# Four graph layers on one core: one block behind the build, another order inside a build slot, eight attention panels for nine

## The chip, the core and the metric

The kernel runs on one NeuronCore of a Trainium2 chip. Its engines are PE (TensorE: matmuls, and PEld for the weight loads beside them), DVE (VectorE), ACT (ScalarE), POOL (GpSimd) and SP (SyncE, which here only issues transfers); each runs its own instructions in order and waits for the others by semaphores. The metric is the device time of one launch in microseconds (us), the median of several runs.

## The reference, cut to what matters

3125 nodes with 64 features, 103125 edges sorted by destination (`dst`), four layers with a residual and a layer norm each.

```
msg = relu(x[src] + edge_attr);  out = relu(((1 + eps) * x + segment_sum(msg, dst)) @ W.T + b)       # layer 0
x = layernorm(x + out)
scores = clip(sum(qk[dst] * qk[src]) / 8, -5, 5)                                                      # layer 1
out = segment_sum(softmax_by_dst(scores) * v[src], dst) @ o_w.T + o_b;  h = layernorm(out + x) * g + b
x = layernorm(x + h)
for _ in range(2): h = segment_sum((h * norm)[src] * w, dst) * norm                                   # layer 2
x = layernorm(x + mean(x, h_1, h_2))
low, high = relu(.) + mean_dst(relu(.)), relu(.) - mean_dst(relu(.));  identity = relu(.)             # layer 3
x = layernorm(x + 3 * sum(softmax(sigmoid(logits) @ W_att.T / 3) * (low, high, identity)))
```

## The kernel before

**The plan.** The graph is turned into two dense matrices over (source, destination), made of one-hot matmuls on the fly: the edge counts (kept on the core as `adj`, one byte per pair) and the edge weights in two halves (sent to HBM, since they don't fit). Layer 1 is then dense attention over all pairs, masked by the counts; layer 2 is two dense products with the weights; layer 3 is one dense product with the counts. An input that breaks the plan's limits takes a general path, edge by edge. A `flag` made during the setup says which path holds, and `when(engine, USUAL)` or `when(engine, GENERAL)` makes each engine load the flag and jump over the other path's code. These inputs take the usual path.

**The build.** One loop (`act_build`, `pe_build`, `dve_build`, ...), written out for 199 slots `u`. The first 176 slots each handle one unit: half of a group `g = u // 2` of destinations.
- POOL gathers rows of `x` by the edges' sources with indirect DMAs (L328, nine per group) for layer 0.
- DVE makes the one-hots of unit u + 2 (`make`, L1485 to L1498); before slot 126 the lower half's one-hots times the weights are ACT's (`times_lo`, L1221).
- PE multiplies them into counts (L1335) and weights (L1352). ACT copies the counts into `adj` (L1211) and the weights' upper half out (`w_out`, L1215); DVE subtracts for the lower half (`lower`, L1505); SP stores both.
- In even slots DVE adds the gathered rows to the edge features (`add_rows`, L1517), ACT takes the relu (L1230), PE sums by destination (L1363), ACT takes the sums (L1238).

**Attention in the build.** As soon as the nodes of a *panel* of 128-node chunks have left layer 0, they are prepared in four slots: slot AT: DVE `residual`, ACT `root`; AT + 1: DVE `normalize`, PE `turn` (L1389), ACT `take_turned` (L1269); AT + 2: PE queries (L1396), ACT `upper_qk` (L1277, L1278), DVE `lower_qk` (L1563, L1565); AT + 3: PE values (L1402), DVE `take_values` (L1571). Then come attention *steps* of at most 512 columns, one or two per slot: PE scores (L1415 and L1418 or L1422) in slot u, ACT `clamp` (L1246) and `exponential` (L1257) or, in the last slots, DVE `clip` (L1579) and ACT (L1253); one slot later DVE `pick` (L1588) masks by counts, and PE `total` (L1433) sums into a *run* of steps with the same destinations; two slots later, where a run ends, DVE `add_run` (L1598, L1600) adds it to `agg`. There are nine panels, which begin at slots 33, 63, 93, 121, 143, 157, 171, 179 and 181; 161 steps; 42 runs. Slots 176 to 198 hold attention alone.

**What sets the order.** Every engine's order inside a slot is written out by hand:

```
for u in range(SLOTS):            # ACT
    times_lo(u + 2); clamp; exponential; take(u)     # take: counts (L1211), then upper half (L1215)
    relu / take_sums; root; take_turned; upper_qk
for u in range(SLOTS):            # DVE
    make(u + 2); normalize; add_run; pick; take_values; clip; residual
    lower(u); add_rows; destinations; add_sums; lower_qk
```

**Behind the build** stand about twenty blocks. Between two blocks all engines meet at a barrier. In the order of time: nine block changes for layer 1's general path (memsets, an edge pass, clearing of semaphores, projections, attention); the layer-1 block (PE L1984, DVE L1993 to L2013, ACT `upper_halves` L1964, DVE `lower_halves` L1969); a general edge pass, a clear, and `dense_weighted` d2 (PE L1717: 11 blocks of 50 matmuls, each on a 3.6 MB block of weights that SP loads, L1670, into one of two buffers; ACT L1703); the h1 block (PE L2054, DVE L2072, L2073, L1969); again edge pass and clear, then d3; the layer-3 block (PE L2054, L2139, L2142, DVE L2166, L2160, ACT L2185, L2193); edge pass, clear, `dense_neighbours` (ACT L1747, DVE L1764, PE L1788, POOL L1735); and the end block (PE L2047, DVE from L2229 on). The barrier between blocks is inferred in the rows by releasers such as `PEq L763`.

## Time and profile before

| what | us |
|---|---|
| median of 3 runs | 1697.78 (1696.63 to 1700.47) |
| the profiled execution, its own time | 1698.59 |
| its span, first to last instruction | 1696.6 |
| PE / DVE / POOL / ACT busy | 1167.3 / 987.1 / 883.2 / 801.6 |
| mean granted TensorE clock | 0.848 of full speed |

By the windows the profiled execution falls into these stages: the setup and the build up to 1197.3; nothing on any computing engine until 1215.0; layer 1's end to 1260.5; the first weighted pass from 1264.3 to 1374.8; 1375.3 to 1390.2 between the passes; the second pass from 1394.4 to 1507.0; layer 3's own part to 1560.5; the last aggregation from 1565.1 to 1645.4; the end. No engine is busy all the time in any of them, so what matters is read from what waits last in each stage.

### The profile page before, as it was taken

Reading aid. Unit: us, or ns where it says so; the run is one execution under the profiler, and the core shown is the slowest. Engines: PE = TensorE matmul, PEld = TensorE weight load, DVE = VectorE, ACT = ScalarE, POOL = GpSimd, SP = SyncE. Lnnn points to the kernel's source line nnn. Section 1 sums busy time; section 2 is a strip of 40 time slices with the busy share of each in tenths; the row PEclk is TensorE's granted clock in tenths of the full one; section 3 lists DMA queues with packets and bytes.
Section 4 is the critical chain, followed back from the end, with each engine's and each line's share of the span. In section 5 each row is a group of like instructions: output and inputs, shape, how many; then the busy total and the mean of one; then the engine's idle time right before and its main releaser. Section 6 shows DMA issues by size and latency. Waiting matters only on the chain. (4 is left out here: it accounts for less than half of the span.)

```text
span 1696.6 us, 24065 instructions
## 1 busy us (share of the span) xinstructions
PE 1167.3 (69%) x7928; PEld 793.8 (47%) x7929; DVE 987.1 (58%) x2048; ACT 801.6 (47%) x1924; POOL 883.2 (52%) x841
## 2 busy tenths in 40 slices
PE   2566667566776667777887888888417757757970
PEld 1455454444544554454554555645314445536330
DVE  5876666655666566675888787877360010033448
ACT  0566556655676557776655555566100000003650
POOL 6777777777777777777777777720200010010000
PEclk8699878977889779996999999999658988875995
DMA  4343333333333333333333233220218868820000
GB/s 88 79 103 102 92 97 80 96 92 84 79 90 96 87 79 94 82 97 80 79 96 97 78 78 79 76 61 1 90 73 362 349 262 345 351 87 1 1 0 19
DMA packets 158904, 181.80 MB, mean 107 GB/s; under 512 B 128772, under 2 KB 131187, under 8 KB 155956
## 3 DMA queue, kind: packets, MB, share of 16 engines
q1 hardware_dynamic: 130066, 151.51, 27.5%
q0 software_dynamic: 26464, 28.43, 7.2%
q8 instruction: 69, 1.13, 0.3%
q10 hardware_dynamic: 2242, 0.21, 0.1%
q14 instruction: 63, 0.52, 0.1%
HBM read 138.27 MB, written 41.81 MB: 106 GB/s over the span
## 5 line engine op out<-in xcount | busy, mean ns | idle before, releaser
L328 POOL DMA_INDIRECT rows_b<-in_x,src_idx x806 | 835.1, 1036 | 254.1 <-issue 245.3
L1352 PE MATMUL ps<-hot_key,hot_p 128*128 128x225 f16 x2112 | 312.1, 313 | 0.0
L1221 ACT ACTIVATE hot_p<-hot_p,w_lo 128x128 f16<-128x128 f16 x768 | 238.2, 388 | 104.8 <-DVE hot_p L1485 104.6
L1352 PEld LDWEIGHTS ps<-hot_key,hot_p 128*128 128x128 f16 x2112 | 239.6, 115 | 59.3 <-issue 11.8
L1717 PE MATMUL ps<-wm,nodes 128*128 128x288 f16 x1100 | 172.4, 325 | 101.6 <-PEq L763 51.7
L1335 PE MATMUL ps<-hot_key,hot_p 128*128 128x225 f16 x1056 | 169.8, 310 | 103.4 <-ACT arena L1211 95.8
L1505 DVE TENSOR_TENSOR w_out<-ps,w_out 128x450 f16<-128x450 f32 x176 | 110.0, 625 | 223.0 <-ACT w_out L1215 222.9
L1433 PE MATMUL ps<-sc,v_one 128*65 128x512 f32 (+4 forms) x444 | 159.6, 484 | 82.4 <-DVE sc L1588 63.1
L1335 PEld LDWEIGHTS ps<-hot_key,hot_p 128*128 128x128 f16 x1056 | 110.4, 111 | 188.8 <-issue 166.6
L1717 PEld LDWEIGHTS ps<-wm,nodes 128*128 128x128 f16 x1100 | 116.4, 107 | 157.2 <-DMA wm<-weight_matrix 55.3
L1490 DVE TENSOR_TENSOR hot_key<-iota_key,key_two 128x678 f16<-128x678 f16 x352 | 180.7, 513 | 12.1
L1363 PE MATMUL ps<-msg_b,hot_dst 128*16 128x66 f32 x1612 | 116.9, 230 | 55.0 <-DVE agg L1526 54.5
L1246 ACT ACTIVATE sc<-ps,five 128x512 f32<-128x512 f32 (+2 forms) x141 | 89.5, 656 | 106.3 <-PE ps L1418 66.0
L1363 PEld LDWEIGHTS ps<-msg_b,hot_dst 128*16 128x16 f32 x1612 | 101.2, 101 | 79.0 <-ACT msg_b L1231 67.8
L1230 ACT ACTIVATE msg_b<-attr_b 128x576 f32<-128x576 f32 x90 | 61.5, 683 | 160.9 <-DVE attr_b L1517 160.9
L1703 ACT ACTIVATE agg<-ps 128x288 f32<-128x288 f32 x22 | 9.0, 411 | 227.9 <-PE ps L1717 227.9
L1433 PEld LDWEIGHTS ps<-sc,v_one 128*65 128x65 f32 x444 | 50.4, 141 | 126.7 <-issue 119.2
L1215 ACT CAST w_out<-ps 128x450 f16<-128x450 f32 x176 | 93.8, 533 | 27.1 <-PE ps L1352 27.0
L1588 DVE SCALAR_TENSOR_TENSOR sc<-sc,arena 128x512 f32<-128x512 f32 (+2 forms) x161 | 103.5, 667 | 3.4 <-ACT sc L1257 0.6
L1494 DVE TENSOR_TENSOR hot_p<-hot_p,hi_two 128x768 f16<-128x768 f16 x176 | 100.8, 573 | 6.1
L1485 DVE TENSOR_TENSOR hot_p<-iota_p,p_two 128x768 f16<-128x768 f16 x176 | 96.5, 548 | 0.3 <-issue 0.2
L1257 ACT ACTIVATE sc<-sc,five 128x512 f32<-128x512 f32 (+2 forms) x141 | 94.7, 695 | 2.4
(260 smaller groups left out, 1364.4 us busy)
## 6 DMA issues: line engine op xcount, KB each, us to landing
wm<-weight_matrix SPq DMA_DIRECT2D x22, 3600.0 KB, 12.2
weight_matrix<-w_out SPq DMA_DIRECT2D x88, 450.0 KB, 3.1
attr_b<-in_edge_attr SPq DMA_DIRECT2D x89, 288.0 KB
rows_b<-in_x,src_idx POOLq DMA_INDIRECT x806
...
```

The lines of the kernel that those rows point to most:

```text
L328: pool.indirect_dma_start(rows_b[:, g % RB, j, :], None, ins["x"], bass.IndirectOffsetOnAxis(ap=src_idx[:, t:t + 1], axis=0)).then_inc(gat ...
L1221: last = nc.scalar.activation(hot_p[:, u % HOT, 2, j, :], hot_p[:, u % HOT, 0, j, :], ACT.Copy, scale=w_lo[:, u * UT + j:u * UT + j + 1])
L1335: mm = pe.matmul(into, lhsT=hot_p[:, u % HOT, 0, i * BT + j, :], rhs=cols, start=(j == 0), stop=(j == BT - 1))
L1352: mm = pe.matmul(into, lhsT=hot_p[:, u % HOT, part, i * BT + j, :], rhs=cols, start=(j == 0 and part == 1), stop=(j == BT - 1 and part == 2))
L1363: mm = pe.matmul(ps_sums[:, j // SG, :], lhsT=hot_dst[:, g % 2, j, :], rhs=msg_b[:, g % 2, j, :], start=(j == 0), stop=(j % SG == SG - 1 o ...
L1433: mm = pe.matmul(sums_bank(s.run)[:, 0:s.w], lhsT=v_one[:, s.c + i, :], rhs=sc[:, n % SR, i * s.w:(i + 1) * s.w], start=(s.first and i == ...
L1485: dve.tensor_tensor(split(hot_p[:, s, 0, :, :]), over_tiles(iota_p, UT, P), pairs(p_two, 0, UT, P), ALU.is_equal).then_inc(equal, 1)
L1490: dve.tensor_tensor(split(hot_key[:, s, i * BT:(i + 1) * BT, :]), over_tiles(iota_key, BT, KPAD), pairs(key_two, i * BT, BT, KPAD), ALU.is ...
L1494: dve.tensor_tensor(split(hot_p[:, s, 1, :, :]), split(hot_p[:, s, 0, :, :]), pairs(hi_two, 0, UT, P), ALU.mult).then_inc(parts_in, 1)
L1505: dve.tensor_tensor(w_out[:, g % 2, h, 1, :, :], ps_weight[h], w_out[:, g % 2, h, 0, :, :], ALU.subtract).then_inc(lo_out, 1)
L1588: dve.scalar_tensor_tensor(probs, probs, math.exp(-CLIP), adj[:, s.c:s.c + s.m, s.d:s.d + s.w], ALU.max, ALU.mult).then_inc(picked, 1)
L1717: mm = pe.matmul(ps_w[b % 2].rearrange("p (u n) -> p u n", n=UW), lhsT=nodes16[:, c, :], rhs=wm[:, k, :, h, c, :], start=(c == 0 and h == ...
```

## The change

The change does three things.

1. **Panels.** The last two panels, chunks 23 and 24, become one of two chunks. It begins at slot 181; panels 7 and 8 began at 179 and 181. Its steps against its own nodes are 192 columns wide and two chunks deep. There are now 164 steps (161), 35 runs (42) and 200 slots (199).
2. **Order inside a slot.** On ACT the counts are taken between `clamp` and `exponential`, `upper_qk` goes ahead of the upper weights, `take_turned` ahead of the relu, and `times_lo` to the end of the slot (ahead of `root` alone). On DVE `take_values` goes ahead of `add_run` and `pick`, and `lower_qk` from the slot's end to ahead of `residual` and `lower`. On PE `turn` goes ahead of `sums`, which never fall in the same slot.
3. **One block behind the build.** The general passes become `Part`s, run inside `when(GENERAL)` with a meeting of their own; the usual path has no barriers there, and its order is kept by semaphores (`halves_in`, `taken_out`, `own_in`, `hi_in`, `lo_in`). What went with it: SP loads both first weight blocks at the block's start (the second one waited for d2's block before), since the layer norm's square has a buffer of its own (`y3`) in place of a part of `wm`; SP clears 37 semaphores in the same block while the others go on to `build_cleared` (before 58, in the first block behind the build, with barriers around); the adds of `o_b`, `ln_b` (L2029) and x + h_1 (L2086) move from POOL to DVE; POOL's clears of `agg` (L1974) stay in the general path alone; POOL's product for the third logit (L1735) starts as soon as `low` is complete instead of in the next block; its reduction (L1772) moves from the end of `dense_neighbours` to the end part's start.

The diff, cut to its core:

```diff
 CLIP = 5.0
-PANELS = ((0, 4), (4, 8), (8, 12), (12, 16), (16, 19), (19, 21), (21, 23), (23, 24), (24, 25))
-
-LH_AT = (0, 512, 0, 512, 0, 512, 768, 384, 0)
-LH_AFTER = (-1, -1, 0, 1, 2, 3, 3, 2, 4)
+PANELS = ((0, 4), (4, 8), (8, 12), (12, 16), (16, 19), (19, 21), (21, 23), (23, 25))
+
+LH_AT = (0, 512, 0, 512, 0, 512, 768, 0)
+LH_AFTER = (-1, -1, 0, 1, 2, 3, 3, 4)
 LH_COLS = 1024
 PANEL_MAX = max(c1 - c0 for c0, c1 in PANELS)
-LAST_W = 64
-assert PANELS[-1] == (CHUNKS - 1, CHUNKS) and LAST_NODES <= LAST_W
+LAST_W = P + 64
+assert PANELS[-1] == (CHUNKS - 2, CHUNKS) and P + LAST_NODES <= LAST_W
...
+        Part = namedtuple("Part", "sp act pool pe dve")
+        met, meetings = sem("general_met"), {}
...
+        def meet(eng):
+            meetings[eng.engine] = 5 + (meetings[eng.engine] if eng.engine in meetings else 0)
+            eng.drain()
+            eng.sem_inc(met, 1)
+            eng.wait_ge(met, meetings[eng.engine])
...
                         g = u // 2
-                        if u + 2 < LATE:
-                            times_lo(u + 2)
                         for n in begun(u):
                             if n not in BY_DVE:
                                 clamp(n)
+                        if u < UNITS:
+                            take_counts(u)
                         for n in begun(u):
                             exponential(n)
+                        for p in panels_at(u, 2):
+                            upper_qk(p)
                         if u < UNITS:
-                            take(u)
+                            take_upper(u)
+                        for p in panels_at(u, 1):
+                            take_turned(p)
                         if u % 2 == 0 and g < NG:
                             relu(g)
                         if u % 2 == 1 and g < NG:
                             take_sums(g)
+                        if u + 2 < LATE:
+                            times_lo(u + 2)
                         for p in panels_at(u, 0):
                             root(p)
...
                             weights(u)
+                        for p in panels_at(u, 1):
+                            turn(p)
                         if u % 2 == 1 and g < NG:
                             sums(g)
-                        for p in panels_at(u, 1):
-                            turn(p)
...
                             make(u + 2)
                         for p in panels_at(u, 1):
                             normalize(p)
+                        for p in panels_at(u, 3):
+                            take_values(p)
                         for n in begun(u - 2):
                             if STEPS[n].last:
                                 add_run(STEPS[n].run)
                         for n in begun(u - 1):
                             pick(n)
-                        for p in panels_at(u, 3):
-                            take_values(p)
                         for n in begun(u):
                             if n in BY_DVE:
                                 clip(n)
+                        for p in panels_at(u, 2):
+                            lower_qk(p)
                         for p in panels_at(u, 0):
                             residual(p)
                         if u < UNITS:
...
                             add_sums(g - 1, bases_of(g - 1))
-                        for p in panels_at(u, 2):
-                            lower_qk(p)
                     dve.wait_ge(added, len(RUNS))
...
-        def dense_weighted(name, passes):
...
-            with nc.Block() as block:
-                @block.sync
-                def _(sp):
-                    with when(sp, USUAL):
-                        if passes == 0:
-                            load_weights(sp, passes, 1)
-                        for b in range(2, NWB):
-                            sp.wait_ge(mm_done, b - 1)
-                            load_weights(sp, passes, b)
...
+            dve.tensor_tensor(h01[:, :, :], x[:, :, :], over_chunks(rows[:, R_OB, :]), ALU.add).then_inc(biased, 1)
+            dve.tensor_tensor(y2[:, :, :], x[:, :, :], over_chunks(rows[:, R_LNB, :]), ALU.add).then_inc(biased, 1)
...
+        def weighted_pe(pe, passes):
+            pe.wait_ge(halves_in, passes + 1)
+            for b in range(NWB):
...
+        def h1_dve(dve, link):
...
+            dve.wait_ge(h1_in, 1)
+            lower_halves(dve, hi1_in)
+            dve.wait_ge(halves_in, 2)
+            dve.tensor_tensor(h01[:, :, :], x[:, :, :], y[:, :, :], ALU.add).then_inc(h01_in, 1)
...
+        def l3_pool(pool):
+            pool.wait_ge(turned3, 1)
+            pool.memset(x_t[D:D + 1, :], 1.0).then_inc(ones3_in, 1)
+
+            pool.wait_ge(own_in, OWN_BANKS)
+            pool.tensor_tensor(y2[:, :, :], low[:, 2, :, :], over_chunks(rows[:, R_ATT + 2, :]), ALU.mult
+                               ).then_inc(logit_in, 1)
...
+        def neighbours_pe(pe):
+            pe.sem_inc(neigh_done, CR)
+            pe.wait_ge(own_in, OWN_BANKS)
+            pe.wait_ge(hi_in, BANKS)
+            pe.wait_ge(lo_in, BANKS)
...
+                with when(sp, GENERAL):
+                    for done in to_clear:
+                        sp.sem_clear(done)
+                    for part in general_l1:
+                        part.sp(sp)
+                        meet(sp)
+                with when(sp, USUAL):
+                    load_weights(sp, 0, 0)
+                    load_weights(sp, 0, 1)
+                for done in build_sems:
+                    sp.sem_clear(done)
+                sp.sem_inc(build_cleared, 1)
+                with when(sp, GENERAL):
+                    write_table(sp, h0_in, 1, h0_table, y2[:, :, :], h0_written)
+                    meet(sp)
+                    for part in general_d2:
...
+                with when(pe, GENERAL):
+                    for part in general_l1:
+                        part.pe(pe)
+                        meet(pe)
+                l1_pe(pe)
+                pe.wait_ge(build_cleared, 1)
+                with when(pe, GENERAL):
+                    meet(pe)
+                    for part in general_d2:
+                        part.pe(pe)
+                        meet(pe)
```

ACT, the slots in which panel 3 is turned and then projected (slots 122 and 123), before, from the relu of slot 122 on; `x_tp` is the turned panel, `qk_hl` and `qk_lh` are the queries' halves, `arena` holds `adj`:

```order
L1230 ACTIVATE msg_b<-attr_b 128x9x64 [waits b_sums_mm,b_summed]
L1231 COPY msg_b<-weight 128x9
L1269 COPY x_tp<-ps 64x512 [waits p_v_mm,p_turn_mm]
L1221 ACTIVATE hot_p<-hot_p,w_lo 128x128 [waits b_equal]
L1221 ACTIVATE hot_p<-hot_p,w_lo 128x128 x5
L1211 CAST arena<-ps 128x25x18 [waits b_counts_mm]
L1215 CAST w_out<-ps 128x450 [waits b_weights_mm]
L1238 COPY by_dst<-ps 16x198 [waits b_agg_mm,b_sums_mm]
L1277 CAST qk_hl<-ps 64x512 [waits a_scored,p_qk_mm]
L1278 CAST qk_lh<-ps 64x512
L1221 ACTIVATE hot_p<-hot_p,w_lo 128x128 [waits b_equal]
```

The same slots of the changed kernel, from the turned panel on:

```order
L1262 COPY x_tp<-ps 64x512 [waits p_v_mm,p_turn_mm]
L1223 ACTIVATE msg_b<-attr_b 128x9x64 [waits b_sums_mm,b_summed]
L1224 COPY msg_b<-weight 128x9
L1214 ACTIVATE hot_p<-hot_p,w_lo 128x128 [waits b_equal]
L1214 ACTIVATE hot_p<-hot_p,w_lo 128x128 x5
L1200 CAST arena<-ps 128x25x18 [waits b_counts_mm]
L1270 CAST qk_hl<-ps 64x512 [waits a_scored,p_qk_mm]
L1271 CAST qk_lh<-ps 64x512
L1208 CAST w_out<-ps 128x450 [waits b_weights_mm]
L1231 COPY by_dst<-ps 16x198 [waits b_agg_mm,b_sums_mm]
L1214 ACTIVATE hot_p<-hot_p,w_lo 128x128 [waits b_equal]
L1214 ACTIVATE hot_p<-hot_p,w_lo 128x128 x5
```

`x_tp` now comes before the relu (that waits for the gathered rows), the queries before the weights' upper half, and the one-hots (`hot_p`) at the slots' ends.

DVE, slots 159 and 160, in which panel 5's queries and values are taken, before (from slot 159's picks on):

```order
L1588 SCALAR_TENSOR_TENSOR sc<-sc,arena 128x384 [waits b_counts_taken,a_exped]
L1505 TENSOR_TENSOR w_out<-ps,w_out 128x450 [waits b_hi_out]
L1563 TENSOR_TENSOR qk_hl<-ps,qk_lh 64x256 [waits p_qk_hi]
L1565 TENSOR_TENSOR qk_lh<-ps,qk_hl 64x256
L1485 TENSOR_TENSOR hot_p<-iota_p,p_two 128x768
L1490 TENSOR_TENSOR hot_key<-iota_key,key_two 128x678 [waits b_equal]
L1490 TENSOR_TENSOR hot_key<-iota_key,key_two 128x678 [waits b_keys_in]
L1494 TENSOR_TENSOR hot_p<-hot_p,hi_two 128x768 [waits b_keys_in]
L1498 TENSOR_TENSOR hot_p<-hot_p,w_lo 128x768 [waits b_parts_in]
L1588 SCALAR_TENSOR_TENSOR sc<-sc,arena 128x384 [waits b_counts_taken,a_exped,b_lo_late_in]
L1588 SCALAR_TENSOR_TENSOR sc<-sc,arena 128x384 [waits b_counts_taken,a_exped]
L1571 COPY v_one<-ps 128x2x64 [waits p_v_mm]
L1505 TENSOR_TENSOR w_out<-ps,w_out 128x450 [waits b_hi_out]
```

and in the changed kernel:

```order
L1583 SCALAR_TENSOR_TENSOR sc<-sc,arena 128x384 [waits b_counts_taken,a_exped]
L1558 TENSOR_TENSOR qk_hl<-ps,qk_lh 64x256 [waits p_qk_hi]
L1560 TENSOR_TENSOR qk_lh<-ps,qk_hl 64x256
L1500 TENSOR_TENSOR w_out<-ps,w_out 128x450 [waits b_hi_out]
L1480 TENSOR_TENSOR hot_p<-iota_p,p_two 128x768
L1485 TENSOR_TENSOR hot_key<-iota_key,key_two 128x678 [waits b_equal]
L1485 TENSOR_TENSOR hot_key<-iota_key,key_two 128x678 [waits b_keys_in]
L1489 TENSOR_TENSOR hot_p<-hot_p,hi_two 128x768 [waits b_keys_in]
L1493 TENSOR_TENSOR hot_p<-hot_p,w_lo 128x768 [waits b_parts_in]
L1566 COPY v_one<-ps 128x2x64 [waits p_v_mm,b_lo_late_in]
L1583 SCALAR_TENSOR_TENSOR sc<-sc,arena 128x384 [waits b_counts_taken,a_exped] x2
L1500 TENSOR_TENSOR w_out<-ps,w_out 128x450 [waits b_hi_out]
```

The queries now stand ahead of the lower half (L1505 before, L1500 after), the values ahead of the picks.

PE, from the end of the first weighted pass to the code of the next general edge pass, before:

```order
L1717 MATMUL ps<-wm,nodes 128x288 x49
L1709 UNCONDITIONAL_BRANCH
L2063 UNCONDITIONAL_BRANCH [waits barrier_Pool_Activation_PE_DVE_SP_release]
L2054 MATMUL ps<-ident,agg 128x64 x25
L2062 UNCONDITIONAL_BRANCH
L857 UNCONDITIONAL_BRANCH [waits barrier_Pool_Activation_PE_DVE_SP_release]
L302 TENSOR_LOAD flag
L302 ISA x2
L302 COMPARE_AND_BRANCH
L874 UNCONDITIONAL_BRANCH
```

and in the changed kernel, where semaphores of the build are used again and show under their old names:

```order
L1909 MATMUL ps<-wm,nodes 128x288 x49
L2288 UNCONDITIONAL_BRANCH
L302 TENSOR_LOAD flag
L302 ISA x2
L302 COMPARE_AND_BRANCH
L1931 UNCONDITIONAL_BRANCH [waits b_by_dst_in]
L1934 MATMUL ps<-ident,agg 128x64 x25
L302 TENSOR_LOAD flag
L302 ISA x2
L302 COMPARE_AND_BRANCH
L877 UNCONDITIONAL_BRANCH [waits general_met]
```

The two waits for a barrier are gone; the test of the flag (the load, the compare and the branch) now stands on both sides of the matmuls.

## Rows read from the trace of the kernel before

**Rows 1.** Windows view: busy us (and instructions) of PE, PEld, DVE, ACT, POOL; granted clock, DMA.

```profile
570.00:590.00 20.00, 14.29 (x93) 10.44 (x91) 10.94 (x24) 9.74 (x28) 15.43 (x16) 0.73 0.41 102
...
1110.00:1130.00 20.00, 18.65 (x140) 11.64 (x139) 12.57 (x29) 14.21 (x29) 6.59 (x7) 1.00 0.30 82
```

**Rows 2.** Page part 5: gathers and ACT's one-hots; busy, mean ns, idle before, releaser.

```profile
L328 POOL DMA_INDIRECT rows_b<-in_x,src_idx x806 | 835.1, 1036 | 254.1 <-issue 245.3
...
L1221 ACT ACTIVATE hot_p<-hot_p,w_lo 128x128 f16<-128x128 f16 x768 | 238.2, 388 | 104.8 <-DVE hot_p L1485 104.6
```

**Rows 3.** Timeline, DVE's L1517: start, duration, [idle before <- releaser], early and at the end.

```profile
576.68 0.76 DVE L1517 TENSOR_TENSOR attr_b<-attr_b,rows_b 128x576 f32<-128x576 f32 x1 [1.82 <-DMA rows_b<-in_x,src_idx]
...
1134.76 0.48 DVE L1517 TENSOR_TENSOR attr_b<-attr_b,rows_b 128x320 f32<-128x320 f32 x1
```

**Rows 4.** Timeline, PE while panel 3 is prepared.

```profile
785.77 2.07 PE L1396 MATMUL ps<-x_tp,w_qk 65*128 65x512 f32 x2 [2.11 <-ACT x_tp L1269]
...
798.05 0.58 PE L1415 MATMUL ps<-qk_hl 128*128 128x512 f16 x1 [1.94 <-DVE v_one L1571]
```

**Rows 5.** Timeline, DVE and PE while panel 5 is prepared.

```profile
1027.45 0.28 DVE L1571 COPY v_one<-ps 128x128 f32<-128x128 f32 x1
...
1027.88 0.46 PE L1415 MATMUL ps<-qk_hl 128*128 128x384 f16 x1 [2.97 <-DVE v_one L1571]
...
1031.82 0.63 DVE L1505 TENSOR_TENSOR w_out<-ps,w_out 128x450 f16<-128x450 f32 x1 [4.09 <-ACT w_out L1215]
```

**Rows 6.** Timeline, DVE after the last one-hots: slots 179, 185, 191 to 192, 194 to 195.

```profile
1137.88 0.68 DVE L1579 TENSOR_SCALAR sc<-ps 128x512 f32<-128x512 f32 x1
...
1162.94 0.69 DVE L1579 TENSOR_SCALAR sc<-ps 128x512 f32<-128x512 f32 x1 [0.30 <-PE ps L1422]
...
1179.99 0.69 DVE L1579 TENSOR_SCALAR sc<-ps 128x512 f32<-128x512 f32 x1 [0.30 <-PE ps L1422]
...
1182.60 0.69 DVE L1579 TENSOR_SCALAR sc<-ps 128x512 f32<-128x512 f32 x1 [0.28 <-PE ps L1422]
...
1189.47 0.68 DVE L1579 TENSOR_SCALAR sc<-ps 128x512 f32<-128x512 f32 x1
...
1192.79 0.68 DVE L1579 TENSOR_SCALAR sc<-ps 128x512 f32<-128x512 f32 x1
```

**Rows 7.** Timeline, PE and DVE at the start of the layer-1 block.

```profile
1215.05 10.90 PE L1984 MATMUL ps<-o_t,agg 65*128 65x65 f32 x50 [17.98 <-PEq L763]
...
1215.05 3.67 DVE L1993 TENSOR_SCALAR stat<-degs 128x25 f32<-128x25 f32 x1 [17.72 <-PEq L763]
```

**Rows 8.** Windows view, four of the microseconds of L1984.

```profile
1216.00:1220.00 4.00, 4.00 (x21) 4.00 (x20) 3.12 (x3) 0.64 (x3) 3.92 (x2) 0.50 0.94 346
```

**Rows 9.** Timeline, from layer 1 into the first weighted pass.

```profile
1258.71 1.83 DVE L1969 TENSOR_TENSOR nodes<-y,nodes 128x1600 f16<-128x1600 f32 x1 [1.66 <-ACT nodes L1964]
...
1264.30 9.41 PE L1717 MATMUL ps<-wm,nodes 128*128 128x288 f16 x50 [38.34 <-PEq L763]
```

**Rows 10.** Timeline, between the two weighted passes.

```profile
1375.26 5.77 PE L2054 MATMUL ps<-ident,agg 128*128 128x64 f32 x50 [0.92 <-PEq L1684]
...
1386.41 3.80 DVE L1969 TENSOR_TENSOR nodes<-y,nodes 128x1600 f16<-128x1600 f32 x1 [1.67 <-ACT nodes L1964]
...
1394.37 13.83 PE L1717 MATMUL ps<-wm,nodes 128*128 128x288 f16 x85 [13.35 <-PEq L763]
```

**Rows 11.** Timeline, after the second weighted pass and into the last aggregation.

```profile
1507.49 5.77 PE L2054 MATMUL ps<-ident,agg 128*128 128x64 f32 x50 [0.92 <-PEq L1684]
...
1559.61 0.89 DVE L2160 TENSOR_TENSOR table_lo<-table,nodes 128x512 f16<-128x512 f32 x2
...
1563.45 3.56 POOL L1735 TENSOR_TENSOR y<-low,rows 128x1600 f32<-128x1600 f32 x1 [47.19 <-SPq L1731]
...
1567.35 0.61 PE L1788 MATMUL ps<-cf,nodes 128*128 128x512 f16 x1 [1.19 <-DVE cf L1764]
```

**Rows 12.** Timeline, the end block's first work on PE.

```profile
1646.88 2.92 PE L2047 MATMUL ps<-ident,agg 128*128 128x128 f32 x25 [1.74 <-PEq L1731]
```

1424 lines of the change are left out of this document (713 added, 711 removed).

## Prediction

> **What bounds the kernel now.** I read the busy times by window first, because the stages have different limits, then in each stage the timeline rows with the longest waits.
>
> In the first half of the build the gathers set the pace. In a window near 570 POOL is busy for 15.43 of 20 us with 16 gathers, while PE, DVE and ACT have a quarter to a half of their time free [rows 1]; the idle time between gathers is put down to issue, 245.3 us over the program [rows 2], so POOL waits for nobody. DVE waits 1.82 us for the gathered rows there [rows 3]. Nothing that DVE, ACT or PE does faster in this half can move the end. Later this turns around: in the window from 1110 POOL has but seven gathers, 6.59 us of work, and with the 0.3 us between two (245.3 / 806) they end near 1118.7, while the last `add_rows` begins at 1134.76 [rows 1 to 3]. The engines are 16 us behind POOL by then. What they lose in the later slots is on the path, and about 14 us can be won there before POOL bounds again: the 16 less some 2 for which even an engine that keeps up waits for rows (1.82 above).
>
> The places where they lose it are the panels' preparations. For panel 3, PE waits 2.11 us for `x_tp`, which ACT copies behind the relu, that needs DVE's sum of the gathered rows; the queries then stand on ACT behind the upper weights, and the steps wait again, 1.94 us, for the values [rows 4]. For panel 5, PE waits 2.97 us for values that DVE copies at 1027.45, behind both picks, and DVE then waits 4.09 us for the upper half of weights that PE could not start [rows 5].
>
> Behind the build nothing runs from 1215.05 - 17.72 = 1197.33 on for 17.72 us [rows 7]: nine block changes, near 2 us each. After that every barrier between blocks shows as a gap with no work in it.
>
> **The change, the build.**
> - *Order, slots before 120.* Earlier counts and one-hots at the slot's end move work under the gathers' pace: 0 (0 to 0).
> - *Panel 3 (slots 121 to 124, 12 us after which the lag behind the gathers grows).* `x_tp` no longer waits behind the relu: most of 2.11 goes. The queries come ahead of the upper weights, and the values ahead of the picks: of 1.94, what the picks take goes, some 1.4. With one more of the same kind for `lower_qk`, that stood last on DVE: 2.1 + 1.4 + 1.0 = 4.5 (3 to 6; the two waits of [rows 4] are 4.05).
> - *Panels 4 and 5.* Of the 2.97 us for the values the picks' time leaves, and what `lower_qk` waited behind `lower`; 4.09 on `lower` is the same loss seen from DVE, not another. I take 2.8 for panel 5 (2.2 to 3.4) and, by the same pattern, 2.3 for panel 4 (1.7 to 2.9). Panel 6 has no more to give than 1; I take 0.4. Sum of panels 3 to 6: 10.0 (5 to 13, under the cap of 14).
> - *One-hots last on ACT.* They are needed by PE two slots later, so a whole slot of slack is left; 0. The price without it stands with the rivals.
> - *Merged panel.* From slot 179 to 185 takes 1162.94 - 1137.88 = 25.06 us for six slots [rows 6]. A slot with no run to add takes 1182.60 - 1179.99 = 2.61; six are 15.7. So two preparations cost 9.4; one goes: 4.7. The steps: a slot that adds two runs takes 1192.79 - 1189.47 = 3.32 [rows 6]. There are seven runs fewer, and each single-chunk step no longer ends one; against it stands one slot more. I expect the slots of full-width pairs at about 2.85 (one run each, between 2.61 and 3.32), and the diagonal slots, with 384 columns per step for 512, at 2.25 (1.95, in proportion to the columns, to 2.61). From slot 185 to the end before: 1197.33 - 1162.94 = 34.4; after: 2.6 + 5 x 2.85 + 6 x 2.25 + 4.5 = 34.9. So the steps give nothing, within -3.5 and +5, and the panel -4 in all (-8 to +1).
>
> Build: -14 (-4 to -20).
>
> **The change, behind the build.**
> - *Nine block changes become one and one jump.* 17.72 us [rows 7] are 1.97 each with a test of the flag and a clear or a skip; a change with no test between the first pass and L2054 is inside a gap of 0.92 that also holds ACT's last copy, so about 0.5. I take 0.5 + 2.0 = 2.5 for what stays: -15.2 (-13.5 to -16).
> - *L1984 at the higher clock.* It runs at a granted clock of 0.50, the lower of the two levels, through a full window [rows 8], after 17.7 idle us. Starting 2.5 us after the build's last totals it may keep 1.00 for a part. If the 10.90 us all ran at 1.00 they would be 5.45. PE is then wide of filling its array (65 rows and columns), and the window shows that being busy for 4.00 of 4.00 us with this work doesn't raise the clock. I take 1 (0 to 2.5).
> - *POOL's adds move to DVE.* Three of some 1.8 us (L1969, of the same size, takes 1.83 [rows 9]); two lie under L1984, one under d3. 0, and no more blocking (below). If L1984 ran in 5.45, the two would still be hidden (3.6 + 0.7).
> - *Layer 1 to d2.* L1969 ends at 1258.71 + 1.83 = 1260.54, L1717 begins at 1264.30 [rows 9]: 3.76 of block changes. PE's tests of the flag now fall while it waits for `halves_in`: -3.6.
> - *d2 with both blocks loaded.* d2 takes from 1264.30 to about 1374.3, 110.0; d3, which already had both, from 1394.37 to about 1506.6, 112.2 [rows 9 to 11]. An early second block doesn't speed a pass whose third load can't be issued until the first block is used. I take +1 (-0.7 to +2.2).
> - *d2 and d3 to L2054.* 0.92 each [rows 10, 11], with ACT's last copy in it. The barrier goes, but the flag is now tested ahead of L2054. -0.1 each (-0.4 to +0.4).
> - *h1 block.* L1969 took 3.80 beside POOL's add and 1.83 without it [rows 9, 10]: -1.97. From its end at 1390.21 to 1394.37 are 4.16 of block changes: -4.1. Together -6.1.
> - *Layer 3 to the last aggregation.* Now: the last halves end at 1560.50, PE is in its stride at 1567.35, after POOL's product (3.56 us from 1563.45) has let DVE's cast go [rows 11]. After: POOL's product starts when `low` is complete, about 1559.8 on this clock, and ends at 1563.4; it can hold DVE's last subtraction and first casts. PE's second chunk is then at about 1564.6: -2.8 (-1.3; -5.9 if POOL held nothing). The Trainium skill ("SBUF — State Buffer", "SBUF: two separate sides") says that the port pair shared by GpSimd and VectorE is an exclusive lock, held for a whole instruction, against DVE operations with two SBUF inputs. By that rule, the last subtraction waits here for POOL's whole product; L1969 above agrees with it.
> - *End.* PE waits 1.74 ahead of L2047 [rows 12], with ACT's copy in it; the barrier and L1772 go: -1.35.
>
> Sum: -15.2 - 1 - 3.6 + 1 - 0.2 - 6.1 - 2.8 - 1.35 = -29.3 (-24 to -34).
>
> All: 1698.59 - 14 - 29.3 = 1655.3 on the profiled execution's own time; it stands 0.8 above the median, so 1654.5 for a median. I say 1655.
>
> **Rivals.**
> 1. *The new order in the build gives nothing* since another wait takes each place (the values wait for PE's projection anyway, the upper weights for `upper_qk`): 1698.6 - 29.3 = 1669.3; with the merged panel's 4 us 1665. For: PE waits at four places of a panel, and only the last of them is read off. Against: the picks ahead of L1571 are plain to see. 0.2.
> 2. *A jump over a general part costs what the block changes did.* The 17.72 us would then be time of reading the flag and fetching code behind far branches, not of barriers, and the general part that is jumped is as long as before, so that length would have to set the price. Gone would be only L1969's 1.97, L1984's 1 and the build's 14, with 1 lost: 1698.6 - 16 = 1683. Against: nine jumps become one, and if each costs the same, eight of the nine shares still go. The Trainium skill ("Runtime: NRT & Kernel Launch", "Instruction fetch mechanics") has it that a taken branch to a target outside the fetched pages must wait for a fetch. One such wait per jump is in my 2.5; nothing in the rows separates it from the barrier. 0.08.
> 3. *Slower: the one-hots come late.* ACT's six one-hot products take 238.2 / 128 = 1.86 us a unit [rows 2]. If PE's weights waited for them wherever attention already fills the slots before 126 (slots 66 to 77 and 96 to 119, 36 of them), it would add to each. The kernel turns slower from 43 / 36 = 1.2 us a slot on; all of 1.86 is 67 us: 1655 + 67 = 1722. Against: ACT has half its time free there (9.74 busy of 20 [rows 1]) and a slot of slack. 0.03, with 0.02 for a time within 0.2%.
> 4. *More than forecast* (the end of the build bound by POOL alone, L1984 at full clock, POOL holding nothing): 1655 - 6 - 2.5 - 3 = 1643 and below. 0.07.
>
> **How the numbers follow.** The forecast, 1643 to 1661, has 0.6; the first rival 0.2, the second 0.08, the fourth 0.07, the third 0.03, and 0.02 for no change. The range takes in the forecast, most of the first rival and the upper part of the fourth: 1641 to 1670. About 0.2% (3.4 us) is what a measurement can tell from no change. Faster 0.95, within it 0.02, slower 0.03.
>
> **What the profile after would show.** Build right: the last `add_run` at about 1183 for 1197.1; the last `add_rows` under 1125; in panel 5's slots no wait over 1.5 us for `v_one`. Merged panel: slots 179 to 185 in about 20 us. Behind the build: PE's first out-projection 2 to 3 us after the last `add_run`; under 0.3 us between the last subtraction of halves and L1909 at both passes; both subtractions at 1.83. POOL's product and DVE's last subtraction should overlap, with the latter near 3 us. I am wrong if over 6 us stay between the build and the out-projection (rival 2), if PE's weights wait for ACT's `hot_p` (rival 3), or if the last `add_rows` stays at 1133 or later (rival 1).

## The result, and the profile after

| | before | changed |
|---|---|---|
| median of 4 runs | 1697.2 us (1694.96 to 1700.47) | 1636.72 us (1631.81 to 1640.49) |
| ratio, 95% interval | | 0.964 (0.9607 to 0.9674) |
| profiled execution's span | 1696.6 | 1632.4 |

The kernel is 60 us faster, where 43 were predicted, and the time lies below the range. A later comparison of the same two kernels gave 0.9675 (0.9626 to 0.9724). The changed kernel's ten runs have a mean of 1635.3, and the differences of means to the kernel before are 61.0 and 55.0 (standard error 2.4 each): 58 us, of which 15 had not been predicted. One slow run of the kernel before, of 2161 us, is left out of every mean below. Single runs of either kernel differ by 10 to 20 us, so a sum read from one pair of traces has to be split into the change's part and the run's.

The stages, from the two traces (starts and ends of the named rows; differences in brackets):

| stage | before | changed |
|---|---|---|
| build, up to the last `add_run` | 1197.3 | 1176.0 (-21.3) |
| gap ahead of the out-projection | 17.7 | 4.7 (-13.0) |
| layer 1's end, to the subtraction of halves | 45.5 | 45.5 |
| gap ahead of the first weighted pass | 3.8 | 0.1 (-3.7) |
| first weighted pass, to the products by node | 111.0 | 111.6 (+0.6) |
| from there to the next subtraction, and the gap behind it | 15.0 + 4.2 | 13.0 + 0.1 (-6.1) |
| second weighted pass | 113.1 | 107.1 (-6.0) |
| layer 3, norm | 26.6 | 26.4 |
| layer 3, projections | 26.4 | 16.2 (-10.2) |
| to PE's second chunk of the last aggregation | 6.9 | 3.8 (-3.1) |
| the last aggregation, to L2047 (L2113 after) | 79.5 | 78.1 (-1.4) |

**The build.** The timeline of the changed kernel, with DVE's last `add_rows` (L1512; [rows 3]), PE's first scores behind panel 5's values and DVE's subtraction after them ([rows 5]):

```profile
1010.36 0.29 DVE L1566 COPY v_one<-ps 128x128 f32<-128x128 f32 x1
...
1010.79 0.32 PE L1410 MATMUL ps<-qk_hl 128*128 128x384 f16 x1 [1.73 <-DVE v_one L1566]
...
1013.79 0.63 DVE L1500 TENSOR_TENSOR w_out<-ps,w_out 128x450 f16<-128x450 f32 x1 [2.21 <-ACT w_out L1208]
...
1121.35 0.49 DVE L1512 TENSOR_TENSOR attr_b<-attr_b,rows_b 128x320 f32<-128x320 f32 x1 [1.85 <-DMA rows_b<-in_x,src_idx]
```

The wait for the values fell from 2.97 to 1.73 (the forecast had none over 1.5), that for the upper half from 4.09 to 2.21. The last `add_rows` now waits for its rows: the gathers set the pace to the end, and no time of DVE, ACT or PE is left to win ahead of it. POOL's last gathers stand in this timeline of POOL:

```profile
1114.18 2.21 POOL L328 DMA_INDIRECT rows_b<-in_x,src_idx  x1 [0.30 <-issue]
...
1117.94 1.78 POOL L328 DMA_INDIRECT rows_b<-in_x,src_idx  x1 [0.30 <-issue]
```

They end at 1119.72, 1.63 us ahead of `add_rows`. I call this distance the lag; it was 1134.76 - 1118.42 = 16.34 before. Followed along the build, from the same two kinds of rows (a group's ninth gather and its `add_rows`):

| group | lag before | lag changed |
|---|---|---|
| 61, ahead of panel 3 | 4.6 | 2.0 |
| 64, behind it | 15.9 | 10.1 |
| 71, ahead of panel 4 | 7.8 | 3.6 |
| 75, behind it | 16.8 | 8.5 |
| 79, ahead of panel 5 | 16.3 | 5.5 |
| 83, behind it | 24.3 | 10.1 |
| 89, the last | 16.3 | 1.6 |

Each preparation costs less (11.3, 9.0 and 8.0 us of lag before; 8.1, 5.0 and 4.6 now), and between panels the engines catch up as long as there is a lag. Over the whole build 14.7 us of lag are gone, which is what the forecast took for its cap of 14.

**The end of the attention.** DVE's timeline, slots 185, 192 and 193, and the last sum ([rows 6]):

```profile
1145.63 0.69 DVE L1574 TENSOR_SCALAR sc<-ps 128x512 f32<-128x512 f32 x1 [0.15 <-PE ps L1417]
...
1162.96 0.55 DVE L1574 TENSOR_SCALAR sc<-ps 128x384 f32<-128x384 f32 x1
...
1165.00 0.55 DVE L1574 TENSOR_SCALAR sc<-ps 128x384 f32<-128x384 f32 x1
...
1175.65 0.35 DVE L1593 COPY agg<-ps 65x192 f32<-65x192 f32 x1 [1.07 <-PE ps L1428]
```

Slot 179 starts at 1124.85, so the six slots with the preparation take 20.8 us (25.1 before); from slot 185 to the end are 30.4 (34.4 before). Slots of full-width pairs take 2.58, those of the diagonal 1.94 to 2.04.

**Behind the build.** The timeline of PE, DVE and POOL ([rows 7, 9 to 12]):

```profile
1180.73 10.93 PE L1849 MATMUL ps<-o_t,agg 65*128 65x65 f32 x50 [5.12 <-issue]
...
1224.41 1.82 DVE L1859 TENSOR_TENSOR nodes<-y,nodes 128x1600 f16<-128x1600 f32 x1 [1.66 <-ACT nodes L1855]
1226.29 15.27 PE L1909 MATMUL ps<-wm,nodes 128*128 128x288 f16 x100 [34.63 <-DVE nodes L1859]
...
1337.89 5.79 PE L1934 MATMUL ps<-ident,agg 128*128 128x64 f32 x50 [0.73 <-ACT agg L1917]
...
1349.07 1.82 DVE L1859 TENSOR_TENSOR nodes<-y,nodes 128x1600 f16<-128x1600 f32 x1 [1.66 <-ACT nodes L1855]
...
1350.95 14.45 PE L1909 MATMUL ps<-wm,nodes 128*128 128x288 f16 x100 [7.26 <-DVE nodes L1859]
...
1499.87 0.88 DVE L2013 TENSOR_TENSOR table_lo<-table,nodes 128x512 f16<-128x512 f32 x2
...
1500.06 4.11 POOL L2053 TENSOR_TENSOR y<-low,rows 128x1600 f32<-128x1600 f32 x1 [33.34 <-ACT low L2037]
...
1504.51 0.61 PE L2100 MATMUL ps<-cf,nodes 128*128 128x512 f16 x1 [0.90 <-DVE cf L2078]
...
1582.58 2.95 PE L2113 MATMUL ps<-ident,agg 128*128 128x128 f32 x25 [0.58 <-ACT agg L2067]
```

Where a barrier stood, PE now begins 0.06 us after the subtraction, twice. Both subtractions take 1.82.

**Two stages that nothing in the change explains.** The windows view of layer 3's projections, of the changed kernel (columns as in [rows 1]):

```profile
1490.00:1494.00 4.00, 4.00 (x32) 4.00 (x31) 3.06 (x10) 2.78 (x6) 0.00 (x0) 1.00 0.00 0
```

and of the kernel before:

```profile
1543.00:1547.00 4.00, 4.00 (x17) 4.00 (x16) 1.72 (x5) 1.42 (x3) 0.00 (x0) 0.50 0.00 0
```

PE is busy all the time in both, with the same matmuls; the granted clock is the higher level (2.4 GHz) in one and the lower (1.2 GHz) in the other, and twice as many fit. The second weighted pass waits for its weights ahead of most blocks in either trace. Both had to be tested for chance.

### The profile page after: what moved, and what is told of

Same layout as the page of the kernel before. It is cut to its first block and busy times, and to the rows that moved or that the text cites. A ratio compares the mean times of both kernels' runs of the same rounds, so it can differ in the third digit from the quotient of the medians.

```text
span 1632.4 us, 23553 instructions
## 1 busy us (share of the span) xinstructions
PE 1146.2 (70%) x7830; PEld 789.0 (48%) x7831; DVE 983.9 (60%) x2035; ACT 782.5 (48%) x1922; POOL 864.8 (53%) x835
## 5 line engine op out<-in xcount | busy, mean ns | idle before, releaser
L1347 PE MATMUL ps<-hot_key,hot_p 128*128 128x225 f16 x2112 | 294.3, 301 | 0.0
L1347 PEld LDWEIGHTS ps<-hot_key,hot_p 128*128 128x128 f16 x2112 | 230.7, 111 | 50.6 <-issue 7.3
L1358 PE MATMUL ps<-msg_b,hot_dst 128*16 128x66 f32 x1612 | 132.6, 247 | 130.4 <-DVE agg L1521 128.8
L1428 PE MATMUL ps<-sc,v_one 128*65 128x512 f32 (+4 forms) x396 | 165.5, 538 | 79.8 <-DVE sc L1583 58.1
L1500 DVE TENSOR_TENSOR w_out<-ps,w_out 128x450 f16<-128x450 f32 x176 | 109.8, 624 | 134.9 <-ACT w_out L1208 133.9
L1358 PEld LDWEIGHTS ps<-msg_b,hot_dst 128*16 128x16 f32 x1612 | 115.4, 109 | 154.1 <-ACT msg_b L1224 145.7
L1330 PE MATMUL ps<-hot_key,hot_p 128*128 128x225 f16 x1056 | 173.9, 315 | 22.2 <-ACT arena L1200 14.2
L1330 PEld LDWEIGHTS ps<-hot_key,hot_p 128*128 128x128 f16 x1056 | 115.6, 114 | 100.7 <-issue 59.0
L1512 DVE TENSOR_TENSOR attr_b<-attr_b,rows_b 128x576 f32<-128x576 f32 x90 | 67.8, 753 | 106.0 <-DMA rows_b<-in_x,src_idx 106.0
```

Source lines behind the costliest of these rows:

```text
L1330: mm = pe.matmul(into, lhsT=hot_p[:, u % HOT, 0, i * BT + j, :], rhs=cols, start=(j == 0), stop=(j == BT - 1))
L1347: mm = pe.matmul(into, lhsT=hot_p[:, u % HOT, part, i * BT + j, :], rhs=cols, start=(j == 0 and part == 1), stop=(j == BT - 1 and part == 2))
L1358: mm = pe.matmul(ps_sums[:, j // SG, :], lhsT=hot_dst[:, g % 2, j, :], rhs=msg_b[:, g % 2, j, :], start=(j == 0), stop=(j % SG == SG - 1 o ...
L1428: mm = pe.matmul(sums_bank(s.run)[:, 0:s.w], lhsT=v_one[:, s.c + i, :], rhs=sc[:, n % SR, i * s.w:(i + 1) * s.w], start=(s.first and i == ...
L1500: dve.tensor_tensor(w_out[:, g % 2, h, 1, :, :], ps_weight[h], w_out[:, g % 2, h, 0, :, :], ALU.subtract).then_inc(lo_out, 1)
```

## The experiments

The account to be tested, called theory A, says: the new order takes away the engines' lag until the gathers bound the build; the merged panel shortens what follows; the single block takes away the gaps; the rest of the 64 us between the two traces is the runs' own variation. The rivals: the gain of the build is the merged panel's, or the one-hots' place alone; the gaps are code fetches, not barriers; the clock of layer 3 is part of the gain.

Differences below are differences of means against the kernel before on the same chip, with the standard error in brackets; ratios carry a 95% interval. A kernel with "one run" was run once: its stages can be read, its time can't be compared to better than the 10 to 20 us between single runs.

### The three parts one by one

**The order alone** (kernel before with the diff's hunks in the loops of ACT and DVE).

```diff
+                        for p in panels_at(u, 2):
+                            upper_qk(p)
                         if u < UNITS:
-                            take(u)
+                            take_upper(u)
...
```

> The kernel before with the new order inside a build slot alone (ACT, DVE, PE); nine panels and the blocks stay. Theory A (the order takes away the engines' lag behind the gathers, and the gathers then set the pace up to the last add_rows): the last add_rows (L1517 of before, 1134.76) comes at 1121 to 1123 with a wait for rows, the last add_run at 1183 to 1186 for 1197.1, the time is 1684 to 1687. Rival B (the build's gain needs the merged panel, or came from it): last add_rows at 1130 or later, time 1692 or more.

Measured: 1675.54 us, ratio 0.9874 (0.9809 to 0.994), difference -19.4 (3.6). Last `add_rows`:

```profile
1114.19 0.49 DVE L1525 TENSOR_TENSOR attr_b<-attr_b,rows_b 128x320 f32<-128x320 f32 x1
```

The last gather ended at 1112.30, so the lag is 1.9; build's end 1174.2. Theory A holds for the lag. The gain is above its figure; in this trace the gathers themselves ended 6 us earlier than in the first trace of the kernel before, and 3 earlier than the mean of the five traces with the old order.

**The merged panel alone.**

```diff
-PANELS = ((0, 4), (4, 8), (8, 12), (12, 16), (16, 19), (19, 21), (21, 23), (23, 24), (24, 25))
+PANELS = ((0, 4), (4, 8), (8, 12), (12, 16), (16, 19), (19, 21), (21, 23), (23, 25))
...
-LAST_W = 64
+LAST_W = P + 64
```

> The kernel before with eight panels for nine alone. Theory A: nothing changes up to the last add_rows (1134 to 1136), and the attention behind it shortens by 7 to 8 us: last add_run near 1190, time about 1690. Rival B: 10 us or more, also ahead of the last add_rows. As predicted (steps give nothing, one preparation goes): 4 us, time 1694.

Measured: 1687.17, ratio 0.9945 (0.9909 to 0.9981), difference -8.7 (2.7). Last `add_rows` at 1132.7, last `add_run` at 1186.5: 53.8 us between them for 62.6. The gain is that of theory A, about twice what was predicted; the lag of the last `add_rows` is still 18.8.

**Both parts of the build, blocks as before.**

> The kernel before with both changes of the build and its blocks behind it as they were. Theory A: the build as in the changed kernel, last add_run at 1176, time 1697 - 21 = 1676; the gap behind the build stays at 17 to 18 us. If the single block changes the build as well (its clears of semaphores, SP's load), the last add_run differs from 1176 by over 3 us.

Measured: 1666.18, ratio 0.9821 (0.9766 to 0.9876), difference -29.1 (2.1); the parts' own add up to 28.1. Build's end 1169.4, gap 17.7. This is 6.6 us from the 1176 of the changed kernel, over the 3 that were to tell whether the single block acts on the build. But the last gather ended 10.3 us earlier here (1109.38 for 1119.72), and the second trace of the changed kernel, below, ends its build at 1166.8; so 3 us were too fine a mark. The runs show no such effect: this kernel's difference and that of the single block add up to the whole. Layer 3's projections took 16.2 here, with all barriers in place.

**The single block alone** (the changed kernel with the old order and nine panels).

> The changed kernel with the old order and the nine panels: the single block alone. By the trace the gaps are worth 13.0 + 3.7 + 4.1 + 2.0 (subtraction beside POOL) + 3.1 + 1.4 + small ones = 28, so 1669. The second weighted pass (5.8 us shorter) and layer 3's projections (10.4 us shorter, at a granted clock of 1.00 for 0.50) are the question: if the single block causes both, 1653 to 1655; if they vary from run to run by themselves, the profile shows either, and the spread of the rounds is over 8 us.

Measured: 1664.41, ratio 0.9805 (0.9751 to 0.986), difference -31.0 (2.3). Gap 4.8, passes 110.3 and 110.9, projections 26.5. The runs spread over 8.2 us. Neither odd stage shows here, so the single block doesn't bring them in every run; whether it makes them more frequent, one trace can't say. 29.1 and 31.0 add up to 60.1; both together gave 61.0 and 55.0.

### Which part of the order

**The one-hots last, in the kernel before.**

```diff
                     for u in range(SLOTS):
                         g = u // 2
-                        if u + 2 < LATE:
-                            times_lo(u + 2)
...
                             take_sums(g)
+                        if u + 2 < LATE:
+                            times_lo(u + 2)
```

> The kernel before with ACT's one-hot products moved to the end of the slot, ahead of root, and nothing else. If the one-hots' place is worth nothing as predicted: build's end at 1195 to 1199, time 1694 to 1698. If it is what takes the engines' lag away in the slots before 126 (lag 9 us behind the gathers in the attention slots near groups 51 to 56 before, 2 us in the changed kernel): lag 2 to 4 us there, and the end 3 to 8 us earlier, since panel 3 starts with less lag; 1689 to 1694.

Measured: 1685.92, ratio 0.9965 (0.9926 to 1.0004), difference -5.8 (2.8). Last `add_rows` and the last gather:

```profile
1117.00 0.48 DVE L1523 TENSOR_TENSOR attr_b<-attr_b,rows_b 128x320 f32<-128x320 f32 x1
```

```profile
1104.37 1.56 POOL L328 DMA_INDIRECT rows_b<-in_x,src_idx  x1 [0.30 <-issue]
```

The lag at the end is 11.1 us (1117.00 - 1105.93), 7 less than the 16 to 20 of the kernels with the old order. In time the interval just includes no change, so the one-hots' own effect rests on the lag of this trace.

**The one-hots first, in the changed kernel.**

> The changed kernel with ACT's one-hot products back at the start of the slot; all else as changed. The lag of the last add_rows behind the last gather is 16 to 20 us in three traces with the old order, 11.1 with the one-hots last alone, 1.6 to 2.3 with the whole new order. If the one-hots' place carries 7 us of its own: lag 7 to 11 us here and about 1641 against 1635 to 1636. If the panels' new places suffice (the lag is gone either way because the gathers catch up with the engines): lag under 4 us, time as the changed kernel.

Measured: 1632.53, ratio 0.9658 (0.9599 to 0.9716), difference -58.7 (2.9), as the changed kernel. Last `add_rows`:

```profile
1116.78 0.48 DVE L1516 TENSOR_TENSOR attr_b<-attr_b,rows_b 128x320 f32<-128x320 f32 x1
```

The last gather ended at 1115.00: lag 1.8. The one-hots' place is worth something only as long as a lag is left. With the turned panels, queries, values and counts at their new places none is left, and it is worth nothing. The two don't add up.

### What the gap behind the build is made of

**General code of layer 1 left out of the changed kernel** (it is not run on these inputs; the test of the flag stays).

```diff
                 with when(pe, GENERAL):
-                    for part in general_l1:
-                        part.pe(pe)
-                        meet(pe)
+                    meet(pe)
```

> The changed kernel with the code of layer 1's general path left out (not run on these inputs): the flag is still tested at the same places, but the jump over the general part is a short one. If fetching code behind the far jump makes the 4.7 us between the build's end and the out-projection: 1.5 to 2.5 us there. If it is the barrier at the build's end and the test of the flag: 4.4 to 4.8.

Measured: 1623.04, one run. Gap 1.5 for 4.7, and the out-projection:

```profile
1163.16 9.17 PE L1849 MATMUL ps<-o_t,agg 65*128 65x65 f32 x50 [1.92 <-issue]
```

The far jump costs 3.2 us, and PE, after a shorter idle stretch, does a part of the out-projection at the higher clock (granted clock 0.77 from 1163 to 1167, 0.50 behind it): layer 1's end takes 43.7 for 45.5.

**General code in seven of the eight blocks between left out of the kernel before, all nine block changes kept** (also not run on these inputs).

> The kernel before, its nine block changes behind the build kept with their tests of the flag, but the general code in seven of the eight blocks between replaced by one instruction for each engine (not run on these inputs); the first block, with the clears of semaphores, stays. If fetching code behind far jumps makes most of the 17.7 us, as the short jump suggested (4.7 us fell to 1.5): 6 to 10 us. If the barriers and the tests make it: 15 to 18 us.

Measured: 1694.89, one run. Gap 13.5 for 17.7: neither 6 to 10 nor 15 to 18. Seven jumps over the general code cost 4.2 together (the gap is 17.7 to 18.1 in the six traces with that code), the barriers, the tests of the flag and the clears of semaphores 13.5.

**The far jump behind layer 1's end.** The usual path gets a copy of layer 1's end ahead of the jump; the jump then falls where each engine waits anyway. PE's part, that of ACT and DVE is the same:

```diff
+                with when(pe, USUAL):
+                    l1_pe(pe)
                 with when(pe, GENERAL):
                     for part in general_l1:
                         part.pe(pe)
                         meet(pe)
-                l1_pe(pe)
+                    l1_pe(pe)
```

> The changed kernel with layer 1's end twice in the code: on the usual path it comes before the far jump over the general part, which PE, ACT and DVE then make while they wait for each other anyway. If the far jump costs 3.2 us and the out-projection 1.7 at the low clock behind it, as in the kernel without the general code: the gap behind the build is 1.5 to 2 us, layer 1's end takes 43.7 for 45.5, and the time is 5 us less, 1630 to 1631. If a jump at the next place costs as much on the path: no change.

Measured: 1629.0, ratio 0.9635 (0.9587 to 0.9683), difference -62.3 (3.1). Gap 1.4, layer 1's end 43.6:

```profile
1166.60 9.04 PE L1849 MATMUL ps<-o_t,agg 65*128 65x65 f32 x50 [1.77 <-PEq L1628]
```

The trace shows the 5.2 us up to the first weighted pass. That pass then took 113.6 for 111.6. From the build's end to the products by node, seven traces with the far jump ahead of layer 1's end take 161.7 us on average and the four without it 158.2, so some 3.6 of the 5.2 arrive there; the pass differs by 3 us from run to run, and whether it gives the rest back for a reason is open. The runs of the changed kernel and of this one overlap.

### POOL's product

**The product in 13 parts,** each as soon as two chunks of `low` are there.

```diff
-            pool.wait_ge(own_in, OWN_BANKS)
-            pool.tensor_tensor(y2[:, :, :], low[:, 2, :, :], over_chunks(rows[:, R_ATT + 2, :]), ALU.mult
-                               ).then_inc(logit_in, 1)
+            for n in range(OWN_BANKS):
+                c0, c1 = n * PER_OWN, min((n + 1) * PER_OWN, CHUNKS)
+                pool.wait_ge(own_in, n + 1)
+                last = pool.tensor_tensor(y2[:, c0:c1, :], low[:, 2, c0:c1, :], att_row[:, c0:c1, :], ALU.mult)
+            last.then_inc(logit_in, 1)
```

> The changed kernel with POOL's product for the third logit in 13 parts, each as soon as its two chunks of low are there, so that POOL is free when layer 3 ends. If POOL's 4.1 us hold DVE's first casts of the last aggregation: PE's second chunk begins 2.4 to 2.8 us after the last subtraction for 3.76. If the tests of the flag on DVE and ACT hold them: still 3.5 to 3.8.

Measured: 1633.92, one run. DVE's casts, the first of which now isn't held, and PE's second chunk:

```profile
1503.60 1.23 DVE L2081 CAST cf<-arena 128x512 f16 x3 [2.19 <-issue]
...
1504.09 0.62 PE L2103 MATMUL ps<-cf,nodes 128*128 128x512 f16 x1
```

The last subtraction ends at 1501.42: 2.67 us for 3.76. POOL's product held the casts for 1.1 us; three casts take 1.23 here and 2.19 beside it.

### The clock in layer 3

**Second traces of both kernels.**

> The changed kernel unchanged, for a second trace and more runs. Theory R (parts of the stages vary from run to run by themselves): layer 3's projections take 16.2 or 26.4 us by the granted clock, the two weighted passes 107 to 112, the build ends within 3 us of 1176, and the runs spread over 8 to 15 us in two groups. Rival (the 10.4 us are the change's): every run within 5 us of 1636 and the projections at 16.2.

Measured: 1635.13, ratio 0.9675 (0.9626 to 0.9724). Projections 26.6 at the lower clock, second pass 107.2, and the build's end at 1166.8, 9 us before the first trace's, because the last gather ended at 1110.4 for 1119.7. The projections in a window of 4 us (columns as in [rows 1]):

```profile
1478.00:1482.00 4.00, 4.00 (x16) 4.00 (x16) 0.86 (x5) 1.49 (x3) 0.00 (x0) 0.50 0.00 0
```

So theory R holds for the projections, which can be slow in the same kernel, and its 3 us for the build were too narrow. The six runs spread over 9.5 us, but not in two groups. The second pass took 107.2 in both traces of the changed kernel and 109.4 to 113.1 in the sixteen others; this stays unexplained.

> The kernel before unchanged, for a second trace. Theory R: build's end within 3 us of 1197.3, the projections at 26.4 or 16.2, the rest within 3 us stage by stage.

Measured: build's end 1192.3 (last gather 1112.6, lag 18.7), projections 26.4, products by node 3.0 us longer at the lower clock. The build's end is 5 us off the first trace's, again over the 3 expected.

**Extra matmuls on PE while DVE does the norm,** in the changed kernel; their results are unused.

```diff
         def l3_pe(pe):
+            for n in range(60):
+                pe.matmul(ps[:, 7 * BANK:8 * BANK].rearrange("p (c d) -> p c d", d=P), lhsT=nodes16[:, 0, :],
+                          rhs=nodes16[:, 0:4, :], start=True, stop=True)
```

> The changed kernel with 60 extra matmuls on PE (nodes16 by itself into an idle bank, results unused) while DVE does layer 3's first norm, so that PE has no idle stretch of 14 us there. If PE's idle time ahead is what lets the granted clock fall in layer 3's projections: they take 16.2 us at a granted clock of 1.00 whatever the run, the median is 3 to 8 us below the changed kernel's 1635 to 1637 and the spread smaller. If the fall comes in the projections themselves, whatever PE did before: 26.5 in some traces still, and no difference in the median.

Measured: 1646.81, ratio 0.9712 (0.967 to 0.9755), difference -50.5 (3.7), where 3 to 8 us less than the changed kernel were expected. It is 7.5 us worse than the changed kernel's 58, with a standard error of 4.1, so this may be chance. The trace is of its fastest run, and has the projections at 16.2.

> The kernel with extra matmuls in layer 3 alone, for a second trace: its first trace lasted 1630.0 us, four of its other runs 1646 to 1652 in all. If the granted clock falls elsewhere instead (the projections, the last aggregation, a weighted pass): a stage 8 to 15 us longer than in the first trace, with the granted clock at 0.50 in it. If it is the gathers: the last one ends 8 us later than 1112.

In this trace, of 1638.7 us, the projections take 26.9, behind 60 extra matmuls and the transposes, all at the higher clock and with no break longer than 1.6 us (windows of 4 us, columns as in [rows 1]):

```profile
1466.00:1470.00 4.00, 4.00 (x20) 1.83 (x19) 3.90 (x4) 0.00 (x0) 0.00 (x0) 1.00 0.01 2
...
1474.00:1478.00 4.00, 2.92 (x25) 2.65 (x25) 2.55 (x8) 2.47 (x7) 0.00 (x0) 1.00 0.00 0
1478.00:1482.00 4.00, 3.17 (x18) 3.20 (x19) 0.34 (x2) 1.67 (x5) 0.00 (x0) 0.84 0.00 0
1482.00:1486.00 4.00, 4.00 (x16) 4.00 (x16) 0.86 (x5) 1.52 (x3) 0.00 (x0) 0.50 0.02 4
```

So the clock falls without the long idle stretch ahead too. Over all traces the projections ran fast in 1 of 7 with barriers and in 8 of 11 without; chance alone would make the two shares so unlike about one time in twenty. Taken at its word, it would make the single block 6 us better on average. The means rather speak against that: what the traces give adds up to 57 us without this stage and to 63 with it, where the runs have 58 (below); with a standard error of some 2 us on either side this does not settle it. What sets the clock there, and whether the barriers have a part in it, stays open.

### The parts together

> The changed kernel with the far jump behind layer 1's end, POOL's third-logit product in parts, and the extra matmuls. The sum of 5 (jump), 1.1 (POOL) and what the extra matmuls give (3 to 8, or nothing): 1621 to 1627, or 1629 without the last.

Measured (jump, POOL in parts, extra matmuls): 1627.58, ratio 0.9596 (0.9549 to 0.9643), difference -68.4 (3.5); the median lies between the two expected values.

> The changed kernel with the far jump behind layer 1's end and POOL's product in parts, without the extra matmuls. If the extra matmuls gain nothing or lose (their own kernel was slower than the changed one): at or below the 1626 to 1628 of the kernel that has all three. If they gain the projections' clock: 1629 to 1632, 3 or more above it.

Measured (jump and POOL in parts): 1625.87, ratio 0.9627 (0.9573 to 0.9681), difference -64.4 (3.7), mean of six runs 1626.6 against 1626.2 with the extra matmuls. These gain nothing that can be seen. Both kernels beat the changed one: 8.9 us lower in the mean of their runs, 6.4 and 10.4 by the differences to the kernel before; the traces' stages have 6.3 of it, or 4.7 behind the first weighted pass.

## Why the prediction fell short

Without layer 3's projections, the differences averaged over all traces of each kind give, beside the predicted:

| term | predicted | measured in traces |
|---|---|---|
| order: lag of the last `add_rows` | -10 | -15.6 (18.2, mean of five with the old order, to 2.6, mean of eleven) |
| gathers' own pace | 0 | -4.1 (1115.5, mean of five, to 1111.4, mean of thirteen; standard error 2.1) |
| merged panel | -4 | -7.5 (61.1 to 53.6 from `add_rows` to the end) |
| gap behind the build | -15.2 | -13.1 |
| out-projection's clock | -1 | 0 |
| layer 1 to the first pass | -3.6 | -3.7 |
| first pass | +1 | +0.6 |
| products by node, subtraction, gap | -6.3 | -7.8 (1.1 of it the clock of the products) |
| second pass | 0 | -1.5 (111.9 to 110.5) |
| to the last aggregation, and the end | -4.2 | -3.9 |
| sum | -43.3 | -57 |

The last sum agrees with the runs' 58. Nine of the eleven lags are 1.6 to 1.9, two are 5.5 and 7.0.

- **The failing step is "Build: -14 (-4 to -20)".** The kernel with the build's two parts alone gained 29.1 us (2.1), over twice the forecast and outside its range; the single block alone gained 31.0 (2.3) for the 29.3 forecast. Each part acted where the forecast said, but was sized too small.
- **Most of it is the sum of the build's order: "Sum of panels 3 to 6: 10.0 (5 to 13, under the cap of 14)".** The lag that went is 15.6 us. The preparations themselves were sized about right: panel 3 gave 11.3 - 8.1 = 3.2 (4.5 predicted), panel 4 4.0 (2.3, above its range), panel 5 3.4 (2.8), together 10.6 for 9.6. Left out was what happens between the panels and before them. A lag that a panel left before was still there when the next panel began; now 2.6 are gone ahead of panel 3, and 2.5 between panels 4 and 5, against 1.6 less caught up between panels 3 and 4. Where the engines have slack against the gathers in plain slots, smaller stalls can take the whole lag away, not just their own sum. In two of the eleven traces 5.5 and 7.0 of lag stayed; why is open.
- **The cap itself** was taken as fixed from one trace. The gathers' end differs by 15 us between traces of kernels with the same 806 gathers (1105.9 to 1120.9). It was 4.1 us earlier on average in kernels with the new order or the one-hots last, with a standard error of 2.1, so this may be chance in part: 112 to 135 of 806 gathers took over 1.15 us, for 132 to 157 with the old order. Why they are slower there was not tried.
- **"One-hots last: 0"** was right in the changed kernel and wrong by itself, by the trace (7 us of lag; in time 5.8 with a standard error of 2.8). Rival 3 didn't happen.
- **The merged panel** was mis-sized in "the steps give nothing": they gave about 3. The preparation gave 4.3 (4.7 predicted). The slots of pairs took 2.58 for 2.85, the diagonal's 1.94 to 2.04 for 2.25; with a run to add in each slot the pace stayed PE's, which is busy for 10.00 of 10.00 us from 1148 on.
- **Behind the build** the sum was right within 2 us, which is partly luck: the gap and the out-projection's clock gave 3 less than forecast, and the stage of the products by node and the second pass, which vary from run to run, 3 more. The gap kept 4.7 for 2.5, since one jump over all of layer 1's general code costs 3.2: the mechanism of rival 2, at a fifth of its price. The Trainium skill ("Runtime: NRT & Kernel Launch", "Instruction fetch mechanics") says that a taken branch to a target outside the fetched pages waits for a fetch, and gives no price; the short jump's gap of 1.5 us for 4.7 agrees with it. The out-projection stayed at the lower clock, by the windows view of the changed kernel:

```profile
1184.00:1188.00 4.00, 4.00 (x20) 4.00 (x20) 1.52 (x1) 0.00 (x0) 0.00 (x0) 0.50 1.05 440
```

- **POOL's product.** PE's second chunk came 3.1 us earlier for 2.8, but not by the path described. The last subtraction was not held (0.88 us for two, 0.89 before), where the forecast had it wait for POOL's whole product: DVE had started it at 1499.87, 0.19 us ahead of POOL. DVE's casts came after 2.18 us in which it waited for nothing that the trace shows and the tests of the flag fall, and POOL then held them for 1.1. POOL took 4.11 for 3.56, so it may have been the one that waited for the subtraction; the trace doesn't say.
- **The range** was too narrow on the faster side: it let the build give up to 20 us and a single run's noise nothing. The time fell to rival 4, "more than forecast" (0.07, 1643 and below). Of its three conditions only the first came, the end of the build bound by POOL, and it was priced at 6 us more; the out-projection stayed at the lower clock, and POOL did hold DVE.
